# First sharpening: its last group is split one tile sooner, and its end turns the first sharpened rows and splits the logits' weights

## The chip, the cores and the metric

One core of a Trainium2 chip runs the whole program. The metric is the device time of one execution in microseconds. Engines are TensorE (PE), VectorE (DVE), ScalarE (ACT), GpSimd (POOL) and SyncE (SP); transfers are issued from the queues of SyncE (with every transposing one) and of GpSimd.

## The reference

x is [2048, 512], adj [2048, 2048]. Four graph layers follow each other, each on the normalised, rectified x, and each is added to x. The change lies in the second layer, which is

```
R = (S + I) / row sums          # S = adj
Xf = Xa = X ; Z = 0
for s in 0, 1:
    logits = (Xa W1) W2 (Xa W3)^T
    A  = softmax over each row's largest logits that hold 0.9 of the mass
    Xf = R Xf ; Xa = A Xa
    Z  = Z + Xf U1[s] + Xa U2[s]
out = layernorm(X + Z) * gamma + beta
```

The kernel computes the logits of the next step from the new Xa with one matrix made of W1, W2 and W3 (w_qk, 0.5 MB). It multiplies both Xf and Xa by the weights of this step and of the next before the second product with A ("weight products").

## The kernel before

The program is a row of stages. `stage` (line 100) builds one: five instruction streams, one for each engine, tied by semaphores, and all engines meet in a barrier before the next stage. Within a stage the order on each engine is written out by hand. This case is about two neighbours: `sharpen` with the tag _s0 (about 836 to 1217 us in the trace) and `reproject` (1218 to 1437).

**`sharpen`, tag _s0, the direct form.** The 16 tiles of 128 rows go in four groups of four. `room` is one buffer of 16384 floats per partition, of which each half holds a group: tiles 8 to 11 lie in the lower half, tiles 12 to 15 in the upper. For a group VectorE finds each row's threshold (`group`, from line 1550 on) and ends with one pass a tile that clears what is under it (line 1635); after each pass it raises y_done. Then, for each tile t:

- ScalarE writes the high float16 half of the row, y_hi (`high_part`, line 1300). There is one buffer y_hi, so it waits until the turn of tile t-1 has landed and VectorE has made tile t-1's low part.
- VectorE writes the rest, y_lo (`low_part`, line 1504), also one buffer.
- SyncE turns both by transposing transfers (`turn`, lines 1181 and 1184): yT_hi has two buffers, yT_lo one. The high turn of t waits for product t-2, the low turn for product t-1.
- TensorE multiplies (`multiply`): 32 matmuls with yT_hi (line 1243) and 16 with yT_lo (line 1246), into two PSUM tiles xo_ps.
- ScalarE takes the sum out (`out_tile`, lines 1310 and 1313), POOL makes its low half (line 1438), and SyncE sends both halves to the tensors rows_xa_hi and rows_xa_lo (`send`, lines 1190 and 1191).

SyncE's order is turn(t), send(t-2) for t from 0 to 15, then send(14), send(15). ScalarE's order at the end is, in `group_direct(3)`: high_part(8), (9), (10), (11) with out_tile(8), (9), (10) one behind and side units of R Xf (`unit_out`) between them, then out_tile(11). Then `last_group`: high_part(12), high_part(13), out_tile(12), high_part(14), out_tile(13), high_part(15), out_tile(14), out_tile(15). VectorE does low_part(8) to (11) within group 3, goes through the small steps that give the row scales rz and the worst value (lines 1646 to 1685), and only then low_part(12) to (15).

POOL, before its part of the last group, reduces the worst value over the partitions (line 1458) and issues three loads for the next stage (line 1461) into the freed lower half of room: two weight matrices of 1 MB each (w32) and w_qk (0.5 MB). After the barrier a branch on the value `missed` decides whether `sharpen_full` and `load_ahead` run; here they are jumped over.

**`reproject`.** Rows of Xa and Xf come turned from memory in chunks of four tiles: `load(i)` issues, on SyncE, a turn of rows_xa_hi, rows_xa_lo, rows_xf_hi and rows_xf_lo (line 2128). Chunks 0 and 1 are issued at once. ScalarE splits w_qk (line 2182) and the two loaded weights (line 2184) into high halves, VectorE makes the low halves (line 2210, three passes, w_qk's first). POOL loads each of the other two weights (line 2156) when VectorE is done with the one in whose place it goes. TensorE computes the factors of chunk 0 (m_q and m_k, line 2288, 24 matmuls, when the Xa rows and w_qk's halves are there). Then for each tile follow the base product (lines 2311 and 2295, 26 matmuls, from turned Xf and Xa rows and the first two weights), m_zf (12) and m_za (12), which need the other two weights split (lines 2188 and 2210).

Of the kernel before, what the change touches and what calls it, by code (L numbers as in the profile page):

```python
# [1092 lines left out]
def sharpen(nc, sem, tag, dims, qk, x_hi, x_lo, new, rounds, room, missed, lost, beside, ahead):  # L1093
# [10 lines left out]

    N, D, NT = dims
# [15 lines left out]
    with Memory(nc) as m:  # L1121
# [40 lines left out]
        ahead_in = sem(f"ahead_in{tag}")  # L1162
# [10 lines left out]
        def _(sp):  # L1173
# [90 lines left out]
        def _(act):  # L1264
# [66 lines left out]
            def group_direct(q):  # L1331
                for j in range(G):
# [7 lines left out]
                    if q and j:  # L1340
                        out_tile(t - 1)
# [4 lines left out]
                unit_out(unit_at(q, G - 1), group_units[q][G - 1])  # L1346
# [82 lines left out]
        def _(pool):  # L1429
# [25 lines left out]
            for q in range(NG + 1):  # L1455
                if q == NG:
# [3 lines left out]
                    for to, source in ahead:  # L1460
# [10 lines left out]
            if ahead:  # L1471
                pool.wait_ge(ahead_in, 16 * len(ahead))

        @block.vector
        def _(dve):
# [74 lines left out]
            def group(q):  # L1550
# [505 lines left out]
def load_ahead(nc, sem, tag, pairs):  # L2056

    got = sem(f"ahead{tag}")
    with nc.Block() as block:
        @block.sync  # L2060
        def _(sp):
            for to, source in pairs:
                sp.dma_start(to, source).then_inc(got, 16)
            sp.wait_ge(got, 16 * len(pairs))


def sharpen_all(nc, tag, size, qk, xa, new, quick_rounds, room, missed, lost, beside, ahead=()):
# [3 lines left out]
    with nc.If(again > 0):  # L2071
        stage(nc, sharpen_full, tag + "full", size, qk, *xa, new, ROUNDS, room)
        if ahead:
            stage(nc, load_ahead, tag, ahead)


def weight_places(room, DT, D):

    w32 = room[:, 0:2 * DT * D].rearrange("p (b n) -> p b n", b=2)
    return w32, room[:, 4096:5120]  # L2080


def reproject(nc, sem, dims, keep, qk, x_hi, x_lo, f_rows, a_rows, weights, room, part, z_rows, base, adj, A8, to, sums, dinv,
# [12 lines left out]
    w32, wqk32 = weight_places(room, DT, D)  # L2096
# [3 lines left out]
    wqk_hi, wqk_lo = (room[:, 5120 + 512 * i:5632 + 512 * i].bitcast(F16) for i in range(2))  # L2100
    z_hi, z_lo = (room[:, 6144 + 512 * i:6656 + 512 * i].bitcast(F16).rearrange("p (b n) -> p b n", b=2) for i in range(2))
    b_out = room[:, 7168:8192].rearrange("p (b n) -> p b n", b=2)
    with Memory(nc) as m:
        turned = m.sb("m_turned", [P, 2, 2, 2 * DT, CH * P], F16)
        id_up = m.sb("m_id_up", [P, P], F16)
# [724 lines left out]
```

## Time and profile before

| | |
|---|---|
| median of 3 runs | 2543.24 us (2543.17 to 2545.43) |
| profiled execution, its own time | 2547.53 us |
| its span in the trace | 2545.7 us |
| TensorE busy | 1802.9 us, 71% |
| VectorE busy | 1748.6 us, 69% |
| ScalarE busy | 1026.8 us, 40% |
| POOL busy | 146.5 us, 6% |
| mean granted clock of TensorE | 0.865 of full |

Times in the rows are microseconds from the start of the span. A row of the timeline is: start, duration, engine, line of the code, operation, what it writes and reads, how many are merged (x32), and in brackets how long the engine was idle before it and what released it. An engine name with a q (SPq, POOLq) is its queue issuing; the duration is that of issuing, not of the transfer. The trace calls room by the name of the tensor it lies in, AT. "DMA to landing" is the time from issue to the semaphore. The granted clock is 1.00 at 2.4 GHz and 0.50 at 1.2 GHz.

### The profile page before, as it was taken

The page shows a single profiled execution, that of the slowest core. Times are in us where ns is not written, and L with a number is a line of the kernel's source. Part 1 is how long each engine was busy: PE and PEld are TensorE (multiplying, and loading weights), DVE is VectorE, ACT ScalarE, POOL GpSimd, SP SyncE. Part 2 cuts the span into 40 slices and gives each one's busy share as a digit, 9 for nine tenths or more (in the row PEclk, how much of TensorE's full clock was granted, in tenths as well). Part 3 has the DMA queues.
Part 4 walks back from the last instruction along what each step waited for, and adds up shares of the span by engine and source line. Part 5 has one row for each costly group of instructions (what it writes and reads, how often), then busy time and mean ns, then how long its engine had stood idle before and what let it go on. Part 6 is the DMA issues. An engine that isn't in the chain of part 4 may idle for free. (4 is left out here: it accounts for less than half of the span.)

```text
span 2545.7 us, 30847 instructions
## 1 busy us (share of the span) xinstructions
PE 1802.9 (71%) x10790; PEld 1065.3 (42%) x10802; DVE 1748.6 (69%) x4093; ACT 1026.8 (40%) x1298; POOL 146.5 (6%) x178
## 2 busy tenths in 40 slices
PE   3968888885676978898599875290744433099998
PEld 2658878884233433343244454150322211044443
DVE  4668999985654589882333289999999973921441
ACT  2568989885662222322211251441605220311220
POOL 1000000000000121111011010000000002100000
PEclk9979999997888989999799987595866767599999
DMA  6610111113110013346855212220402227100001
GB/s 213 248 59 26 25 29 25 25 29 116 59 42 31 17 39 70 79 91 141 150 163 148 78 19 46 37 50 0 81 13 54 40 50 246 69 17 1 1 1 67
DMA packets 249046, 171.42 MB, mean 67 GB/s; under 512 B 195032, under 2 KB 216408, under 8 KB 245720
## 3 DMA queue, kind: packets, MB, share of 16 engines
q1 hardware_dynamic: 233520, 142.72, 21.1%
q0 software_dynamic: 10960, 25.70, 4.2%
q10 hardware_dynamic: 4448, 1.57, 0.3%
q8 instruction: 57, 0.93, 0.2%
q14 instruction: 61, 0.50, 0.1%
HBM read 77.03 MB, written 50.99 MB: 50 GB/s over the span
## 5 line engine op out<-in xcount | busy, mean ns | idle before, releaser
L1243 PE MATMUL xo_ps_s<-xs,yT_hi_s 128*128 128x512 f16 x1024 | 238.7, 394 | 274.0 <-DMA yT_hi_s<-y_hi_s 274.0
L586 PE MATMUL acc<-VB,A 128*128 x2048 | 376.5, 254 | 75.7 <-DVE off L553 73.4
L586 PE MATMUL acc<-VB,off 128*128 x2048 | 374.7, 255 | 0.0
L461 ACT ACTIVATE step<-A,d_step 128x1024 bf16<-128x1024 f32 x256 | 275.0, 1141 | 36.9 <-DVE A L551 36.0
L1243 PEld LDWEIGHTS xo_ps_s<-xs,yT_hi_s 128*128 128x128 f16 x1024 | 102.6, 101 | 403.8 <-issue 241.9
L586 PEld LDWEIGHTS acc<-VB,A 128*128 128x128 bf16 x2048 | 206.8, 101 | 92.8 <-issue 54.9
L586 PEld LDWEIGHTS acc<-VB,off 128*128 128x128 bf16 x2048 | 203.4, 99 | 2.8
L1511 DVE SCALAR_TENSOR_TENSOR work_s<-AT,mid_i_s 128x2048 f16<-128x2048 f32 x84 | 192.9, 2346 | 0.0
L1064 PE MATMUL o_ps_l<-n_x,M 128*128 128x512 f16 x512 | 112.8, 384 | 106.0 <-ACTq L1070 106.0
L551 DVE TENSOR_TENSOR A<-step,AT 128x2048 bf16<-128x2048 bf16 x128 | 156.0, 1219 | 31.2 <-ACT step L461 31.2
L553 DVE TENSOR_TENSOR off<-AT,A 128x2048 bf16<-128x2048 bf16 x128 | 156.8, 1225 | 4.4
L1231 PE MATMUL f_ps_s<-f_in_hi_s,A 128*128 128x256 f16 x512 | 125.2, 290 | 23.9 <-DMA f_in_lo_s<-rows_zf_lo 15.9
L1218 PE MATMUL lg_ps_s<-kh,qs 128*128 128x512 f16 x128 | 60.6, 474 | 91.4 <-ACT AT L1278 83.9
L1231 PE MATMUL f_ps_s<-f_in_lo_s,A 128*128 128x256 f16 x512 | 124.3, 288 | 0.0
L1064 PEld LDWEIGHTS o_ps_l<-n_x,M 128*128 128x128 fp8e4 x512 | 50.6, 99 | 168.2 <-ACTq L1070 106.4
L2613 PE MATMUL q_o<-n_term,A 128*128 128x512 f16 x512 | 114.5, 383 | 3.2 <-PEq L111 3.2
L1246 PE MATMUL xo_ps_s<-xs,yT_lo_s 128*128 128x512 f16 x512 | 115.7, 379 | 0.0
L1231 PE MATMUL f_ps_s<-xs,A 128*128 128x512 f16 x512 | 115.3, 384 | 0.0
L1504 DVE SCALAR_TENSOR_TENSOR y_lo_s<-AT,y_hi_s 128x2048 f16<-128x2048 f32 x32 | 73.7, 2302 | 60.0 <-DMA yT_lo_s<-y_lo_s 48.9
L1286 ACT ACTIVATE wh_mean<-AT,nmid_s 128x2048 fp8e5<-128x2048 f32 x28 | 56.1, 2002 | 127.3 <-DVE nmid_s L1525 127.3
L1293 ACT ACTIVATE work_s<-AT,ntop_s 128x2048 fp8e4<-128x2048 f32 x16 | 32.0, 2002 | 178.2 <-DVEq L1642 177.1
L1278 ACT ACTIVATE AT<-lg_ps_s,npeak_s 128x2048 f32<-128x2048 f32 x32 | 62.5, 1953 | 66.6 <-DVE npeak_s L1498 66.6
(380 smaller groups left out, 3230.0 us busy)
## 6 DMA issues: line engine op xcount, KB each, us to landing
adj_rows<-in_adj SPq DMA_DIRECT2D x16, 1024.0 KB, 5.5
adj<-adj_rows SPq DMA_DIRECT2D x16, 512.0 KB, 2.9
A<-s_rows SPq DMA_DIRECT2D x8, 1024.0 KB, 6.9
AT<-adj POOLq DMA_DIRECT2D x16, 512.0 KB, 4.6
enc<-num SPq DMA_DIRECT2D x16, 260.0 KB, 4.6
enc_in<-enc SPq DMA_DIRECT2D x16, 260.0 KB, 2.7
A<-in_x SPq DMA_DIRECT2D x4, 1024.0 KB, 12.8
xs<-in_x SPq DMA_DIRECT2D x1, 4096.0 KB, 16.4
```

The lines of the kernel that those rows point to most:

```text
L461: nc.scalar.activation(step[:, k % 2, e, :], s_bc[:, b, half * HALF:(half + 1) * HALF], ACT.Sigmoid, bias=keep["d_step"][:, bass.ds(h * NT ...
L551: nc.vector.tensor_tensor(on[:, k % SLOTS], step[:, k % 2], near, ALU.mult).then_inc(on_done, 1)
L553: nc.vector.tensor_tensor(off[:, k % SLOTS], near, on[:, k % SLOTS], ALU.subtract).then_inc(off_ready, 1)
L586: return nc.tensor.matmul(acc[j][:, g, :], (on, off)[g][:, (2 * i + k) % SLOTS, e, bass.ts(j, P)], VB[:, h % 2, 4 * i + 2 * k + e, g].rear ...
L1064: last = nc.tensor.matmul(o_ps[t % 2][:], A_T(k, t), part[:, k, :], start=(k == 0 and s == 0), stop=(k == NT - 1 and s == 1))
L1231: nc.tensor.matmul(f_ps[u % 2][:], A8[:, k, bass.ts(t, P)], part[:, k, :], start=(k == 0 and s == 0), stop=False)
L1243: nc.tensor.matmul(o_ps[b][:], yT_hi[:, b, k, :], x[:, k, :], start=(k == 0 and s == 0), stop=False)
L1246: last = nc.tensor.matmul(o_ps[b][:], yT_lo[:, k, :], x_hi[:, k, :], start=False, stop=(k == NT - 1))
L1278: nc.scalar.activation(rows[:, q % 2, j, :], lg_ps[:], ACT.Exp, bias=npeak[:, j:j + 1], scale=LOGIT_SCALE ** -2, accum_out=Z[:, q % 2, j:j ...
L1504: v.scalar_tensor_tensor(out=y_lo[:], in0=rows[:, t // G % 2, t % G, :], scalar=SPLIT, in1=y_hi[:], op0=ALU.mult, op1=ALU.subtract).then_i ...
L1511: own.did(v.scalar_tensor_tensor(out=half, in0=of[:, j, :], scalar=mid[:, j:j + 1], in1=of[:, j, :], op0=ALU.is_gt, op1=ALU.mult, accum_ou ...
L2613: last = nc.tensor.matmul(o_ps[t % 2][:], A_T(k, t), part[:, k, :], start=(k == 0 and s == 0), stop=(k == NT - 1 and s == len(parts) - 1))
```

## The change

In the sharpening of step 0:

- ScalarE's high_part(12) moves from behind out_tile(11) to ahead of out_tile(10), high_part(13) ahead of out_tile(11), and in the last group each high_part stands two tiles ahead of its output rather than one. VectorE's low_part(12) moves to right behind the last pass of line 1635, ahead of the small steps.
- SyncE, behind turn(15) and send(13), waits for the sends of tiles 0 to 3 and turns the first 512 rows of rows_xa_hi and rows_xa_lo into a place in room's lower half (`first`); the stage's end waits for it.
- ScalarE, behind out_tile(13), waits for the loads and writes w_qk's high half; VectorE writes its low half behind low_part(15).

In reproject these turns, the split of w_qk and the waits for them are gone; chunk 0's Xa rows are read from `first`; the output buffers that lay there have tensors of their own. The branch that is jumped over does the same again for the case that it is taken.

```diff
 def sharpen(...)
@@ block.sync
                 turn(t)
                 if t >= 2:
                     send(t - 2)
+            if ahead:
+                for b in range(2):
+                    sp.wait_ge(sent[b], 96)
+                for to, source in first_rows:
+                    sp.dma_start_transpose(to, source).then_inc(ahead_turned, 16)
             send(NT - 2)
             send(NT - 1)
+            if ahead:
+                sp.wait_ge(ahead_turned, 16 * len(first_rows))
@@ block.scalar
             def group_direct(q):
+                ends = q == NG - 1
                 for j in range(G):
...
                     if q and j:
+                        if ends and j == G - 1:
+                            unit_out(unit_at(q, j), group_units[q][j])
+                            high_part(t + 1)
                         out_tile(t - 1)
...
-                unit_out(unit_at(q, G - 1), group_units[q][G - 1])
+                if ends:
+                    high_part(G * q + 1)
+                else:
+                    unit_out(unit_at(q, G - 1), group_units[q][G - 1])
                 if q:
                     out_tile(G * q - 1)

             def last_group():
                 t = G * (NG - 1)
-                high_part(t)
-                for t in range(t + 1, NT):
+                ahead_by = 2 if direct else 1
+                if not direct:
                     high_part(t)
-                    out_tile(t - 1)
-                out_tile(NT - 1)
+                for t in range(t + ahead_by, NT):
+                    high_part(t)
+                    out_tile(t - ahead_by)
+                if ahead:
+                    act.wait_ge(ahead_in, 16 * len(pairs))
+                    nc.scalar.activation(w_high_to, whole_w, ACT.Copy, scale=U_SPLIT).then_inc(ahead_high, 1)
+                for t in range(NT - ahead_by, NT):
+                    out_tile(t)
@@ block.vector, group(q), behind the passes of line 1635
+                elif q == NG - 1:
+                    low_part(G * q)
@@ block.vector, end
-            for j in range(G):
+            for j in range(1 if direct else 0, G):
                 low_part(G * (NG - 1) + j)
+            if ahead:
+                dve.wait_ge(ahead_high, 1)
+                v.scalar_tensor_tensor(out=w_low_to, in0=whole_w, scalar=U_SPLIT, in1=w_high_to, op0=ALU.mult,
+                                       op1=ALU.subtract).then_inc(ahead_low, 1)
+                dve.wait_ge(ahead_low, 1)
 def reproject(...)
@@ block.sync
-                for s, (parts, done) in ((1, (a_rows, a_turned)), (0, (f_rows, f_turned))):
+                for s, (parts, done) in ((1, (a_rows, a_turned)), (0, (f_rows, f_turned)))[i == 0:]:
@@ block.scalar
-            nc.scalar.activation(wqk_hi, wqk32, ACT.Copy, scale=U_SPLIT).then_inc(qk_high, 1)
@@ block.vector
-            dve.wait_ge(qk_high, 1)
-            low(wqk_lo, wqk32, wqk_hi).then_inc(qk_low, 1)
@@ block.tensor
+            def rows_of(i, s):
+                return first if i == 0 and s == 1 else turned[:, i % 2, s]
...
-                pe.wait_ge(a_turned[i], 32)
+                if i:
+                    pe.wait_ge(a_turned[i], 32)
...
-            pe.wait_ge(qk_low, 1)
             factors(0)
```

## Rows read from the trace of the kernel before

**Rows 1.** The page, part 1: busy time of each engine.
```profile
PE 1802.9 (71%) x10790; PEld 1065.3 (42%) x10802; DVE 1748.6 (69%) x4093; ACT 1026.8 (40%) x1298; POOL 146.5 (6%) x178
```

**Rows 2.** Timeline (start us, us, engine, line, operation), products of tiles 11 to 15.
```profile
1152.84 3.62 PE L1246 MATMUL xo_ps_s<-xs,yT_lo_s 128*128 128x512 f16 x16
...
1164.73 5.71 PE L1243 MATMUL xo_ps_s<-xs,yT_hi_s 128*128 128x512 f16 x13 [8.27 <-DMA yT_hi_s<-y_hi_s]
...
1179.29 7.07 PE L1243 MATMUL xo_ps_s<-xs,yT_hi_s 128*128 128x512 f16 x32 [1.09 <-DMA yT_hi_s<-y_hi_s]
...
1206.91 3.62 PE L1246 MATMUL xo_ps_s<-xs,yT_lo_s 128*128 128x512 f16 x16
...
1213.54 0.43 SPq L1191 DMA_DIRECT2D rows_xa_lo<-xo_lo_s  x1
```

**Rows 3.** Timeline, what feeds those products: VectorE, ScalarE and SyncE's queue.
```profile
1140.43 2.34 DVE L1635 SCALAR_TENSOR_TENSOR AT<-AT,top_end_s 128x2048 f32<-128x2048 f32 x1
...
1146.17 1.96 SPq L1184 DMA_TRANSPOSE yT_lo_s<-y_lo_s  x1
...
1147.95 3.01 DVE L1635 SCALAR_TENSOR_TENSOR AT<-AT,top_end_s 128x2048 f32<-128x2048 f32 x1
...
1155.78 0.16 DVE L1685 TENSOR_REDUCE worst_row_s<-worst_s 128x1 f32<-128x4 f32 x1
...
1157.75 1.89 ACT L1300 ACTIVATE y_hi_s<-AT 128x2048 f16<-128x2048 f32 x1
```

**Rows 4.** Timeline, the loads ahead and the turn issued beside them.
```profile
1164.85 0.38 POOL L1458 PARTITION_ALL_REDUCE worst_row_s<-worst_row_s  x1 [5.77 <-issue]
...
1165.11 1.71 POOL L1461 DMA_DIRECT2D AT<-in_L_gnn_U  x2
...
1166.60 7.75 SPq L1181 DMA_TRANSPOSE yT_hi_s<-y_hi_s  x1
```

**Rows 5.** By tile, DMA landing times: yT_hi_s (1095:1215), AT (1160:1200), m_turned (1210:1260).
```profile
DMA to landing us min/median/max: 4.3/4.4/12.6
...
DMA to landing us min/median/max: 6.8/9.3/10.9
...
DMA to landing us min/median/max: 4.7/11.3/17.6
```

**Rows 6.** Windows of 1 us: length, busy of PE, PEld, DVE, ACT, POOL, clock, DMA, GB/s.
```profile
1160.00:1161.00 1.00, 0.00 (x0) 0.00 (x0) 1.00 (x1) 0.00 (x0) 0.00 (x0) 0.74 0.10 21
1170.00:1171.00 1.00, 1.00 (x5) 0.37 (x3) 0.00 (x0) 0.00 (x0) 0.00 (x0) 0.64 1.03 385
```

**Rows 7.** Timeline, the start of the stage of weight products.
```profile
1218.27 1.06 ACT L2182 ACTIVATE AT<-AT 128x1024 f16<-128x1024 f32 x1 [6.36 <-PEq L111]
...
1218.27 2.68 SPq L2128 DMA_TRANSPOSE m_turned<-rows_xa_hi  x1
...
1221.63 5.63 DVE L2210 SCALAR_TENSOR_TENSOR AT<-AT 128x1024 f16<-128x1024 f32 x3 [24.98 <-issue]
...
1225.36 0.94 POOL L2156 DMA_DIRECT2D AT<-in_L_gnn_U  x1 [6.45 <-DVE AT L2210]
...
1227.17 5.20 PE L2288 MATMUL m_q<-m_turned,AT 128*128 128x512 f16 x12 [16.64 <-DMA m_turned<-rows_xa_lo]
...
1227.57 0.76 POOL L2156 DMA_DIRECT2D AT<-in_L_gnn_U  x1 [1.26 <-DVE AT L2210]
...
1244.33 1.91 ACT L2188 ACTIVATE AT<-AT 128x2048 f16<-128x2048 f32 x1 [6.94 <-DMA AT<-in_L_gnn_U]
...
1244.33 1.03 PE L2311 MATMUL m_base<-xs,m_id_up 128*128 128x512 f16 x2 [9.37 <-DMA m_turned<-rows_xf_lo]
...
1246.28 2.29 DVE L2210 SCALAR_TENSOR_TENSOR AT<-AT 128x2048 f16<-128x2048 f32 x1 [6.56 <-ACT AT L2188]
...
1252.36 2.75 PE L2295 MATMUL m_zf<-AT,m_turned 128*128 128x512 f16 x12
```

More of the change, by code:

```diff
@@ L1161, in sharpen @@
         hi_turned, lo_turned = ([sem(f"{n}_turned{i}{tag}") for i in range(2)] for n in ("hi", "lo"))
-        ahead_in = sem(f"ahead_in{tag}")
+        ahead_in, ahead_turned, ahead_high, ahead_low = (sem(f"ahead_{n}{tag}") for n in ("in", "turned", "high", "low"))
+        pairs, (whole_w, w_high_to, w_low_to), first_rows = ahead if ahead else ((), (None,) * 3, ())
         block = m.block()
@@ L1459, in _ @@
                     pool.wait_ge(lo_done, G * (NG - 1) + 1)
-                    for to, source in ahead:
+                    for to, source in pairs:
                         pool.dma_start(to, source).then_inc(ahead_in, 16)
@@ L1471, in _ @@
             if ahead:
-                pool.wait_ge(ahead_in, 16 * len(ahead))
+                pool.wait_ge(ahead_in, 16 * len(pairs))
         @block.vector
@@ L2053, in _, with load_ahead @@
                 do(v.tensor_scalar(missed[:], worst_row[:], 0.0, None, ALU.is_gt))
-def load_ahead(nc, sem, tag, pairs):
-    got = sem(f"ahead{tag}")
+def load_ahead(nc, sem, tag, pairs, split, first_rows):
+    got, high = sem(f"ahead{tag}"), sem(f"split{tag}")
+    whole, w_high, w_low = split
     with nc.Block() as block:
@@ L2063, in _ @@
                 sp.dma_start(to, source).then_inc(got, 16)
-            sp.wait_ge(got, 16 * len(pairs))
+            for to, source in first_rows:
+                sp.dma_start_transpose(to, source).then_inc(got, 16)
+            sp.wait_ge(got, 16 * (len(pairs) + len(first_rows)))
+        @block.scalar
+        def _(act):
+            act.wait_ge(got, 16 * (len(pairs) + len(first_rows)))
+            nc.scalar.activation(w_high, whole, ACT.Copy, scale=U_SPLIT).then_inc(high, 1)
+        @block.vector
+        def _(dve):
+            dve.wait_ge(high, 1)
+            nc.vector.scalar_tensor_tensor(out=w_low, in0=whole, scalar=U_SPLIT, in1=w_high, op0=ALU.mult,
+                                           op1=ALU.subtract).then_inc(high, 1)
+            dve.wait_ge(high, 2)
 def sharpen_all(nc, tag, size, qk, xa, new, quick_rounds, room, missed, lost, beside, ahead=()):
@@ L2073, in sharpen_all @@
         if ahead:
-            stage(nc, load_ahead, tag, ahead)
+            stage(nc, load_ahead, tag, *ahead)
 def weight_places(room, DT, D):
     w32 = room[:, 0:2 * DT * D].rearrange("p (b n) -> p b n", b=2)
-    return w32, room[:, 4096:5120]
+    wqk = room[:, 4096:5120], room[:, 5120:5632].bitcast(F16), room[:, 5632:6144].bitcast(F16)
+    return w32, wqk, room[:, 6144:8192].bitcast(F16).rearrange("p (c n) -> p c n", c=2 * DT)
 def reproject(nc, sem, dims, keep, qk, x_hi, x_lo, f_rows, a_rows, weights, room, part, z_rows, base, adj, A8, to, sums, dinv,
@@ L2095, in reproject @@
     qs, kh, kl = qk
-    w32, wqk32 = weight_places(room, DT, D)
+    w32, (_, wqk_hi, wqk_lo), first = weight_places(room, DT, D)
     w_hi, w_lo = (room[:, 4096 * i:4096 * i + 4096].bitcast(F16).rearrange("p (i n) -> p i n", i=NW) for i in (2, 3))
@@ L2287, in factors @@
                         for k, (a, w) in enumerate(((0, wqk_hi), (DT, wqk_hi), (0, wqk_lo))):
-                            last = nc.tensor.matmul(ps[:], w[:, bass.ts(n * DT + c, P)], turned[:, i % 2, 1, a + c, :],
+                            last = nc.tensor.matmul(ps[:], w[:, bass.ts(n * DT + c, P)], rows_of(i, 1)[:, a + c, :],
                                                     start=(c == 0 and k == 0), stop=(c == DT - 1 and k == 2))
@@ L2294, in product @@
                     for k, (a, w) in enumerate(passes):
-                        last = nc.tensor.matmul(ps[:], turned[:, t // CH % 2, s, a + c, bass.ts(t % CH, P)], w[:, n, bass.ts(c, D)],
+                        last = nc.tensor.matmul(ps[:], rows_of(t // CH, s)[:, a + c, bass.ts(t % CH, P)], w[:, n, bass.ts(c, D)],
                                                 start=(start and c == 0 and k == 0), stop=(stop and c == DT - 1 and k == 2))
```

16 lines of the change are left out of this document (8 added, 8 removed).

## The prediction

> **What bounds the kernel now.** I read the page first, then the timeline of the last 80 us of the first sharpening and of the first 40 us of the stage behind it, then the landing times of the transfers in both, then the granted clock in windows of 1 us. On the page TensorE is busy for 71% of the span [rows 1]: it sets the pace nearly everywhere, and a gap of TensorE in a stage whose other engines have nothing left to do is time of the kernel. The change works on two such places.
>
> The first is the end of the sharpening. The second half of tile 11's product ends at 1152.84 + 3.62 = 1156.46, that of tile 15 at 1206.91 + 3.62 = 1210.53 [rows 2]: 54.1 us for four products. A high half of 32 matmuls takes 7.07 us and a low half of 16 takes 3.62 [rows 2], so each further matmul is (7.07 - 3.62) / 16 = 0.216 us, a product of 48 is 10.36 and four are 41.5. So 12.6 us are lost there: 8.27 us of waiting for the turned high half of tile 12, 1.09 for that of tile 13 [rows 2], and 3.2 mostly by the clock. TensorE's granted clock goes from full to half between 1160 and 1161, some 4.2 us after it fell idle, and comes back between 1170 and 1171, 6 us after work began again [rows 6]; 12 matmuls at half clock took 5.20 us (0.43 each), against 2.75 for 12 at full clock [rows 7].
>
> The second is the start of the weight products. TensorE waits until 1227.17 for the first turned rows, is done with both factors some 8 us later, waits again from 1234.96 to 1244.33 for the turned feature rows, and starts the third product at 1252.36 [rows 7].
>
> **Part 1: the last group, one tile sooner.** Before, ScalarE writes tile 12's high half at 1157.75, behind the output of tile 11, though the row was ready when VectorE's first pass ended at 1140.43 + 2.34 = 1142.8 [rows 3]. Now it stands ahead of the output of tile 10. ScalarE is free then, so it runs at 1142.9 to 1144.8. Its turn is queued on SyncE behind the low turn of tile 11 (issued at 1146.17, 1.96 us long [rows 3]) and the two sends of tile 9 (about 1.5 us), so it is issued near 1149.7 and lands 4.4 us later [rows 5], at 1154.1, before product 11 ends. The low part of tile 12 moves into VectorE's chain behind the last pass (1147.95 + 3.01 = 1151.0 [rows 3]) and takes 2.3 us like the pass at 1246.28 [rows 7]; what is queued behind it, the row scales and the worst value, comes 2.3 us later, at 1155.8 + 2.3 = 1158.1 [rows 3]. The scales are next wanted by the output of tile 12, at 1166 or later. The worst value is wanted by POOL, which gets to it only after tile 11's low output near 1159.1 (its reduction starts at 1164.85 after 5.77 us of idle time [rows 4]). That cover is 0.9 us thick; beyond it each us would move the loads ahead by as much. I price this at nothing.
>
> So product 12 follows product 11 at once and ends at 1166.6. The high turn of tile 13 goes out near 1160, before the loads, and lands near 1164.3, so product 13's high half runs from 1166.6 to 1173.6. Its **low turn** must wait for the end of product 12 (one buffer) and is issued at about 1166.85. That is where the gain is partly given back. The loads ahead (2.5 MB) are issued from 1165.11 to 1167.4 as before, and in the kernel before it was the high turn of tile 13, issued at 1166.60, that met them: its issue took 7.75 us [rows 4] and it landed after 12.6 us, where 4.4 is usual [rows 5]. Now the low turn comes a quarter of a microsecond later than that one and meets the same loads. Bounds of its landing: 4.4 us (no collision) and 17.6 (the longest turn beside loads, in the next stage [rows 5]); I take 12.6, the row that stands at the same place against the same loads. It lands at 1179.4, TensorE stands for 5.8 us, over 4.2, so the clock falls and 12 matmuls cost 0.21 us more each, 2.5. Lost: 5.8 + 2.5 = 8.3 instead of 12.6. From there each turn lands before its product wants it (tile 14's low turn near 1190 against 1192, tile 15's near 1200 against 1202). Part 1 brings **4.3 us**, between 12.6 and, with 17.6, a loss of 0.8.
>
> **Part 2: the turns of the first rows at the sharpening's end.** They are issued behind the send of tile 13, near 1199, in front of the sends of tiles 14 and 15. Before, the same pair was issued at 1218.27 and TensorE had it at 1227.17, 8.9 us later [rows 7]. So it lands near 1208, while product 15 runs until 1206; the last send is issued 3 us behind that product (before: 1213.54 against 1210.53 [rows 2]), near 1209. The pair is hidden with about 1 us to spare. Of SyncE's queue only tile 14's send is held, and no one waits for that. I take nothing; the bound is in the slower rival.
>
> **Part 3: the weights split sooner.** One ScalarE pass of 1.06 us and one VectorE pass of about 1.1 (the three passes at 1221.63 take 5.63, two of them 2.29 [rows 7]) move into the sharpening. There ScalarE and VectorE stand idle between tile outputs, so they cost nothing; the wait for the loads (10.9 us at most [rows 5], over by 1178) stands in front of ScalarE's outputs of tiles 14 and 15, which are wanted from 1195.
>
> **Part 4: the start of the weight products,** in the old times. TensorE starts its factors near 1219, or 1221.6 if it is as late as VectorE, instead of 1227.17. The feature rows take the place of the first pair on the queue, so they land near 1227.2 rather than at 1244.33, and the first base product runs from about 1229 to 1235. Then the next limit stands: the third product waits for the two loaded weights. Their loads hang on VectorE's splits. VectorE's first pass starts at 1221.63, 2.3 us after the ScalarE pass it needs was over [rows 7]. I take that start as fixed and drop one pass: the second split ends at 1221.63 + 2 x 2.29 = 1226.2, and the second load goes out 1.3 us sooner than 1227.57. Before, it landed at 1244.33 [rows 7], 16.8 us after issue. With the same length it lands at 1243.0, and ScalarE's and VectorE's passes bring the third product to 1247.3 instead of 1252.36, 5.1 us sooner. TensorE has been idle for over 10 us then, so 12 matmuls take 5.20 and not 2.75. Part 4 brings 5.1 - 2.5 = **2.6 us**. Bounds: 1.2, if the feature rows land only with that load, and 8.4, if the load takes 10.9 us as the loads ahead did [rows 5]. I take 2.6, as turns are queued beside these loads as before.
>
> The Trainium skill (Runtime: NRT & Kernel Launch, "Instruction fetch mechanics") has a reason why VectorE's start would not move: a taken branch out of the fetched window costs a fetch before work goes on, and the skipped repair code lies right before this stage. By that rule the gain of part 4 is 2.6; were the start free, VectorE would begin near 1220.2, and it would be 4.1.
>
> **Sum.** The profiled execution: 2547.5 - 4.3 - 2.6 = 2540.6. The median of the runs is 4.3 us lower, 2543.24, so I forecast 2543.2 - 6.9 = **2536.3 us**. Everything behind these places shifts as a whole: the rest of the weight products is paced by TensorE.
>
> **Rivals.**
> A, no collision: the low turn of tile 13 lands in time, and all 12.6 us are won: 12.6 + 2.6 = 15.2, 2528.0 us. For it: far fewer bytes than the loads. Against it: the turn at 1166.60 [rows 4]. The Trainium skill (DMA: Bandwidth & Descriptors, "Queues, rings and completion order") says that an engine takes turns between the queues packet by packet; by that rule a small turn would get its share beside the loads and this rival would hold. The landing of 12.6 us speaks against it. Chance 0.12.
> B, the weights of the next stage land sooner (10.9 us after issue): 4.3 + 8.4 = 12.7, 2530.5 us. For it: one turn pair less in the queue. Against it: turns are still queued on it. Chance 0.13.
> C, the low turn is held for 17.6 us: -0.8 + 2.6 = 1.8, 2541.4 us. For it: turns were held that long beside loads. Chance 0.18.
> D, slower: the two turns of first rows hold the last send. If each takes 17.6 us from its issue (the second near 1201.5), they land at 1219, the send behind them at about 1220, where it landed near 1215.5 before. That is 4.5 us later and no gain of part 1, less 2.6: +1.9, 2545.1 us. It decides once the pair lands later than 1209, and makes the kernel slower from about 1216. Against it: no loads run beside the pair. Chance 0.05.
> That the change does nothing of what it says is hardly possible, as the order of the work is fixed in the program; unknown effects elsewhere get 0.04.
>
> **Chances and range.** The forecast has 0.48, about 2534 to 2539. A measurement of this kernel can tell about 0.2% (5.1 us) from no change. Faster by more: 0.44 of the forecast, A, B and 0.02 of C, 0.71. Within: 0.04 + 0.16 + 0.03 and 0.01 of the unknown, 0.24. Slower by more: 0.05 (the far end of D and the unknown). The range goes from A to C, 2528.0 to 2541.5; it leaves out D, the unknown and the far halves of A and C.
>
> **What would show it.** Part 1: y_hi of tile 12 near 1143, product 12 at 1156.3 without a wait, and a wait of TensorE of some 6 us inside product 13, before its low half; product 15 ends near 1206. Part 2: the last send within 3.2 us of product 15's end. Part 4: factors within 4 us of the stage's start, base before 1230 (old times), and a wait of over 10 us for the split weights before the third product. I am wrong if that wait inside product 13 is missing or over 8 us, or if the loads of the next stage take other than 15 to 18 us.

## The result

The changed kernel takes **2531.57 us** (median of 5 runs, 2528.14 to 2536.47), the kernel before 2543.61 us in the runs beside them: a ratio of 0.9947 with a 95% interval of 0.9929 to 0.9965. In a later series of runs, beside other versions, it took 2528.71 us against 2546.36: 0.9932 (0.9919 to 0.9944). So it is faster by 12.0 us in one series and 17.7 in the other; both intervals lie clear of 1, though the gain is well under 2%. The first time lies within the stated range, 4.7 us under the forecast of 2536.3 and within 1.1 us of rival B.

The profiled execution took 2528.14 us, the shortest of the five. Two lines of its page:

```profile
span 2526.4 us, 30848 instructions
...
PE 1796.1 (71%) x10790; PEld 1060.0 (42%) x10802; DVE 1748.9 (69%) x4093; ACT 1028.0 (41%) x1298; POOL 147.6 (6%) x178
```

The end of the sharpening in the timeline of the changed kernel (up to here this execution runs 2.07 us ahead of the one of before; all of that is in the attention stage, which the change doesn't touch). These lines answer to [rows 2 to 4]:

```profile
1138.35 2.34 DVE L1657 SCALAR_TENSOR_TENSOR AT<-AT,top_end_s 128x2048 f32<-128x2048 f32 x1
...
1140.79 1.91 ACT L1309 ACTIVATE y_hi_s<-AT 128x2048 f16<-128x2048 f32 x1 [5.74 <-DVEq L1661]
...
1149.14 2.29 DVE L1526 SCALAR_TENSOR_TENSOR y_lo_s<-AT,y_hi_s 128x2048 f16<-128x2048 f32 x1 [0.26 <-DVE AT L1657]
...
1150.76 3.62 PE L1255 MATMUL xo_ps_s<-xs,yT_lo_s 128*128 128x512 f16 x16
...
1154.21 7.07 PE L1252 MATMUL xo_ps_s<-xs,yT_hi_s 128*128 128x512 f16 x32
...
1163.11 0.38 POOL L1480 PARTITION_ALL_REDUCE worst_row_s<-worst_row_s  x1 [6.11 <-issue]
...
1163.37 1.71 POOL L1483 DMA_DIRECT2D AT<-in_L_gnn_U  x2
...
1164.58 7.07 PE L1252 MATMUL xo_ps_s<-xs,yT_hi_s 128*128 128x512 f16 x32
...
1164.82 6.97 SPq L1186 DMA_TRANSPOSE yT_lo_s<-y_lo_s  x1
...
1175.74 5.14 PE L1255 MATMUL xo_ps_s<-xs,yT_lo_s 128*128 128x512 f16 x16 [4.10 <-DMA yT_lo_s<-y_lo_s]
...
1176.96 2.14 POOL L1460 TENSOR_TENSOR xo_lo_s<-xo_s,xo_hi_s 128x512 f16<-128x512 f32 x1 [11.33 <-issue]
...
1197.98 3.62 PE L1255 MATMUL xo_ps_s<-xs,yT_lo_s 128*128 128x512 f16 x16
...
1204.62 0.43 SPq L1193 DMA_DIRECT2D rows_xa_lo<-xo_lo_s  x1
```

Tile 12's high half is written at 1140.79, as soon as VectorE's first pass is over, and product 12 (1154.21) follows product 11 (1150.76 + 3.62) at once. The low turn of tile 13, issued at 1164.82, takes 6.97 us to issue, and the low half of product 13 waits 4.10 us for it and then takes 5.14 us in place of 3.62. From the end of product 11 (1154.38) to that of product 15 (1201.60) are **47.2 us, where it was 54.1** [rows 2]. The last send goes out 3.0 us behind product 15, as before: the two turns of first rows (issued at 1195.1 and 1197.0) hold nothing. The landing times by tile, of yT_lo_s from 1140 to 1205, then the windows of 1 us (columns as in [rows 6]), where the clock falls with the wait and where it comes back in the next stage:

```profile
DMA to landing us min/median/max: 4.3/4.3/10.9
...
1175.00:1176.00 1.00, 0.26 (x1) 0.13 (x2) 0.21 (x1) 0.00 (x0) 0.00 (x0) 0.71 1.15 349
...
1223.00:1224.00 1.00, 1.00 (x5) 0.42 (x4) 0.00 (x0) 0.00 (x0) 0.00 (x0) 0.89 1.65 262
```

The start of the weight products, answering to [rows 7]:

```profile
1212.87 4.49 DVE L2254 SCALAR_TENSOR_TENSOR AT<-AT 128x2048 f16<-128x2048 f32 x2 [23.88 <-issue]
...
1213.15 2.29 PE L2334 MATMUL m_q<-AT 128*128 128x512 f16 x5 [11.55 <-issue]
...
1215.46 0.94 POOL L2201 DMA_DIRECT2D AT<-in_L_gnn_U  x1 [5.46 <-DVE AT L2254]
...
1217.67 0.76 POOL L2201 DMA_DIRECT2D AT<-in_L_gnn_U  x1 [1.26 <-DVE AT L2254]
...
1218.08 3.17 PE L2334 MATMUL m_q<-AT 128*128 128x512 f16 x7 [2.64 <-issue]
...
1224.71 0.59 PE L2356 MATMUL m_base<-xs,m_id_up 128*128 128x512 f16 x2
...
1227.65 1.91 ACT L2232 ACTIVATE AT<-AT 128x2048 f16<-128x2048 f32 x1 [0.34 <-DMA AT<-in_L_gnn_U]
...
1231.95 2.76 PE L2341 MATMUL m_zf<-AT,m_turned 128*128 128x512 f16 x12 [1.46 <-DVE AT L2254]
```

TensorE's first matmul starts at 1213.15, and in the middle of the factors it stands for 2.64 us with nothing to wait for ("issue"). The base product starts at 1224.71 without a wait. The second load is issued at 1217.67 and landed 10.0 us later, ScalarE is ready for it just then (0.34 us), and m_zf starts at 1231.95, when the second split is done. The barrier before this stage and the one behind it, as events on VectorE's queue, in the kernel before (first two lines):

```profile
L111 DVEq EVENT_SEMAPHORE  x1: 21/21/21, 1217.2 to 1217.2; - x1
...
L111 DVEq EVENT_SEMAPHORE  x1: 21/21/21, 1437.7 to 1437.7; - x1
```

and in the changed kernel:

```profile
L111 DVEq EVENT_SEMAPHORE  x1: 21/21/21, 1208.3 to 1208.3; - x1
...
L111 DVEq EVENT_SEMAPHORE  x1: 21/21/21, 1417.3 to 1417.3; - x1
```

The stage took 220.5 us and takes **209.0**. The two places make 6.9 + 11.5 = 18.4 us of the 19.3 between the two spans (the attention stage adds 2.1, and the other stages take 1.2 back). That is more than the medians show (12.0 in the same series), since one profile of each kernel was compared: the changed kernel's is its shortest execution, and that of the kernel before, 2547.53 us, lies above its median. Which part of the 18.4 us belongs to the change was the first thing to clear up.

### The profile page after: what moved, and what is told of

It reads as the page before. It is cut to its first block and busy times, and to the rows that moved or that the text cites. A ratio compares the mean times of both kernels' runs of the same rounds, so it can differ in the third digit from the quotient of the medians.

```text
span 2526.4 us, 30848 instructions
## 1 busy us (share of the span) xinstructions
PE 1796.1 (71%) x10790; PEld 1060.0 (42%) x10802; DVE 1748.9 (69%) x4093; ACT 1028.0 (41%) x1298; POOL 147.6 (6%) x178
## 6 DMA issues: line engine op xcount, KB each, us to landing
A<-in_x SPq DMA_DIRECT2D x4, 1024.0 KB, 12.6
xs<-in_x SPq DMA_DIRECT2D x1, 4096.0 KB, 16.4
```

## The experiments

"Four products" is the time from the end of product 11 to that of product 15; "stage" is from barrier to barrier around the weight products; times "after the barrier" count from its event on VectorE's queue. Medians are compared within one series of runs. The ratio beside them rests on all runs of the series and not on the two medians; the two can differ by some 2 us.

**The last group alone.** The kernel before, with the part of the change in `group_direct`, `last_group` and low_part(12), nothing else:

```diff
+                        if ends and j == G - 1:
+                            unit_out(unit_at(q, j), group_units[q][j])
+                            high_part(t + 1)
                         out_tile(t - 1)
...
+                elif q == NG - 1:
+                    low_part(G * q)
```

> The kernel before with the new order of the last group alone (high parts two tiles ahead, low part of tile 12 sooner); the next stage as before. Theory (the two places are independent and add up): the sharpening gets about 6.9 us shorter, as in the changed kernel (four products from 1156.5 to 1210.5 before, 54.1 us, against 47.2 after), TensorE stands once inside product 13, for 4 to 6 us, and the weight products begin as before (m_za of the first tile ends 39.4 us after the stage's first operation): 2543.6 - 6.9 = 2536.7 us. Rival (the gain of the next stage comes from the last group's order too, since transfers meet it at another time): the weight products get shorter as well, under 2533 us.

Measured: 2536.06 us against 2545.04, ratio 0.9974 (0.9963 to 0.9986). Four products take 47.5 us. In its timeline, the low half of product 13 with its wait and, in the next stage, the second load, ScalarE's passes over both weights and the base product:

```profile
1179.44 5.13 PE L1246 MATMUL xo_ps_s<-xs,yT_lo_s 128*128 128x512 f16 x16 [4.39 <-DMA yT_lo_s<-y_lo_s]
...
1222.42 0.75 POOL L2168 DMA_DIRECT2D AT<-in_L_gnn_U  x1 [1.26 <-DVE AT L2222]
...
1230.75 3.70 ACT L2200 ACTIVATE AT<-AT 128x2048 f16<-128x2048 f32 x2
...
1233.18 0.60 PE L2323 MATMUL m_base<-xs,m_id_up 128*128 128x512 f16 x2 [2.96 <-DMA m_turned<-rows_xf_lo]
...
1240.49 2.75 PE L2307 MATMUL m_zf<-AT,m_turned 128*128 128x512 f16 x12
```

ScalarE takes both loaded weights in one go from 1230.75; the second load, issued at 1222.42, landed after 9.3 us by its landing time, and the stage takes 213.8 us. This stage is the same code as before, where the load landed after 16.7 us and the stage took 220.5. So the same code can differ by 6.7 us from one profile to the other, and up to that much of the 11.5 may not be the change's. One profile of each doesn't tell whether chance or the group's new order made the difference; the median stays over the 2533 us under which the rival put it.

**The turns and the split alone.** The changed kernel with the group's order undone:

```diff
-                ahead_by = 2 if direct else 1
-                if not direct:
-                    high_part(t)
+                ahead_by = 1
+                high_part(t)
```

> The changed kernel with the old order of the last group: the turns of the first rows, the split of w_qk and the new place of both remain. Theory: the end of the sharpening takes 54 us as before, with the wait of 8.3 us before product 12, and the next stage gets to the end of its first m_za 11.5 us sooner (27.9 us after its first operation in place of 39.4): 2543.6 - 11.5 = 2532.1 us if the profiled execution of the changed kernel stands for all, or 2543.6 - 5.1 = 2538.5 if what the median of the changed kernel shows (12.0 in all, of which 6.9 are the group's) is the usual size. Rival (the turns hold the last sends): the last send comes more than 3.3 us behind the end of product 15 and over half of the gain is lost.

Measured: 2537.31 us against 2545.04, ratio 0.9978 (0.9968 to 0.9988). Four products take 54.9 us, with the old waits of 8.28 and 1.96 us; the stage takes 211.2 us. The last send goes out 3.0 us behind product 15 (1212.75 against 1209.74), so the turns cost nothing here. The first product that needs the other two weights took longer in this profile:

```profile
1240.63 4.45 PE L2331 MATMUL m_zf<-AT,m_turned 128*128 128x512 f16 x12 [2.03 <-DVE AT L2244]
```

After a wait of 2.03 us these 12 matmuls took 4.45 us, at a granted clock of 0.50 for the most part (windows 1241 to 1244), in place of 2.76 in the changed kernel; that and 0.5 us of later start are the 2.2 us between 211.2 and 209.0. By the medians the group's order gives 9.0 us and this part 7.7, together 16.7; by the ratios 6.6 and 5.6, together 12.2. The changed kernel's own gain in its two series was 12.0 and 17.7 by the medians, 13.5 and 17.3 by the ratios. So the parts add up within what the series differ by.

**No loads beside the turns.** The changed kernel without the two loads of 1 MB at the end of the sharpening. This kernel leaves out the load of the base product's weights, so its output isn't the reference's:

```diff
-                    for to, source in pairs:
+                    for to, source in pairs[2:]:
                         pool.dma_start(to, source).then_inc(ahead_in, 16)
```

> The changed kernel without the two loads of 1 MB at the end of the sharpening (w_qk's load stays), so the first two weights of the weight products aren't loaded and the base product isn't the reference's. Theory (the wait inside product 13 is the low turn held by these loads): its 4.1 us and the slow clock's 1.5 are gone, the four products take 41.5 us, the kernel about 5.6 us less than the changed one. Rival (the turn of the low half is late because it is issued late, whatever runs beside it): the wait inside product 13 stays at 3 us or more.

Measured: 2522.77 us against 2545.04. The low turn of tile 13 and the low half of product 13:

```profile
1166.66 3.40 SPq L1186 DMA_TRANSPOSE yT_lo_s<-y_lo_s  x1
...
1173.33 3.62 PE L1255 MATMUL xo_ps_s<-xs,yT_lo_s 128*128 128x512 f16 x16
```

No wait, four products in 41.4 us, just four times 10.36: 5.8 us less than in the changed kernel, where 5.6 were expected. This shows that the wait in product 13 comes from the loads.

**The turned pair again.** The changed kernel, with the turns of the first Xa rows issued again in the stage of weight products, behind those of the Xf rows:

```diff
-                for s, (parts, done) in (...)[i == 0:]:
+                for s, (parts, done) in (...)[::-1 if i == 0 else 1]:
```

> The changed kernel, but the weight products' stage issues the turns of its first Xa rows again, behind those of the Xf rows; nothing reads them. The queue carries as many turns as before. Theory (the second load of weights landed after 10.0 us in place of 16.8 since one pair of turns fewer is queued beside it): it lands 15 to 18 us after its issue again, m_zf waits for it, and the stage's start loses 4 to 6 us against the changed kernel. Rival (the landing depends on where the loads fall within the row of turns): it lands within 12 us as in the changed kernel and the time changes by under 1.5 us.

Measured: 2529.32 us; stage 209.2 us, second load landed after 9.9 us. The load still landed within 12 us, so the theory (fewer turns beside the loads let them land sooner) fell.

**The kernel before, again,** for a second profile, unchanged.

> The kernel before once more, for a second profile. Theory (the second load's landing 16.8 us after its issue was chance): the stage of weight products takes about 213.8 us as in the kernel with the group's order alone, not 220.5, and that load lands within 11 us. Rival (the last group's old order makes it late): 220.5 us again.

Measured: 2545.90 us against 2546.36 in its series. Its start of the stage:

```profile
1229.31 0.76 POOL L2156 DMA_DIRECT2D AT<-in_L_gnn_U  x1 [1.26 <-DVE AT L2210]
...
1242.39 1.91 ACT L2188 ACTIVATE AT<-AT 128x2048 f16<-128x2048 f32 x1 [2.97 <-DMA AT<-in_L_gnn_U]
...
1243.26 1.04 PE L2311 MATMUL m_base<-xs,m_id_up 128*128 128x512 f16 x2 [6.28 <-DMA m_turned<-rows_xf_lo]
```

The second load lands 13.1 us after its issue, the fourth turn (rows_xf_lo) keeps TensorE until 1243.26, and the stage takes 217.5 us. So the stage took 220.5 and 217.5 us in the two profiles of the kernel before, and 213.8 with the same code behind the group's new order: it varies, and both the loads and the fourth turn vary with it. The theory's 213.8 us and 11 us were not met, nor the rival's 220.5. Four products took 56.2 us in this one.

**The changed kernel, again.**

> The changed kernel once more, beside the others. Theory (its gain is 6.7 us in the sharpening and 4.8 in the weight products, whose start in the kernel with the group's order alone took 4.8 us more; the 6.7 us more in the profiled execution of the kernel before were a late landing of that execution): 11.5 us under the kernel before, the stages 374.9 and 209.0 us as in its first profile. Rival (the stage of weight products gained 11.5 us by the change and the other profiles are the odd ones): over 15 us under the kernel before.

Measured: 2528.71 us against 2546.36, 17.65 less; four products 47.4 us, stage 208.9 us. The theory's 11.5 us is too little; the rival's number, over 15, is met. The two profiles of this series account for it: 56.2 - 47.4 = 8.8 us in the four products and 217.5 - 208.9 = 8.6 in the stage, 17.4 in all. In seven other profiles with both the turns and the split in the sharpening the stage took 208.9 to 209.4 us; the eighth is the 211.2 above. With w_qk's split still in the stage it took 213.8, 217.5 and 220.5. Executions of the changed kernel range from 2525.87 to 2536.47 us all the same, and what the longer ones lose no profile shows.

**Which part makes the landing sure?** Two kernels, each the changed one with one half taken back. First, the split stays in the sharpening and the first rows are turned in the next stage:

```diff
-                return first if i == 0 and s == 1 else turned[:, i % 2, s]
+                return turned[:, i % 2, s]
```

> The changed kernel, but the first rows are turned in the stage of weight products as before (four turns, Xa's first); the split of w_qk stays in the sharpening, so the loads go out some 0.9 us sooner than before, as in the changed kernel. Theory (TensorE's start hangs on the turns: it waits for Xa's rows until about 10.5 us after the barrier and for Xf's, the fourth turn, which are caught by the loads): base begins 20 us or more after the barrier, the stage takes 213 to 218 us, 4 to 9 more than the changed kernel's 209.0, all but 1 us of the stage's gain is that of the turns. Rival (the loads' moment decides, 0.9 us sooner lets them land 10 us after issue): the stage takes 211 us or less.

Second, the turns stay in the sharpening and w_qk is split in the next stage:

```diff
+            nc.scalar.activation(wqk_hi, wqk32, ACT.Copy, scale=U_SPLIT).then_inc(qk_high, 1)
             for i in range(2):
...
+            low(wqk_lo, wqk32, wqk_hi).then_inc(qk_low, 1)
```

> The changed kernel, but w_qk is split in the stage of weight products as before; the turns of the first rows stay in the sharpening. Theory (as above): TensorE's factors wait for the split only (about 5.6 us after the barrier in place of 4.9), base begins within 19 us of the barrier, m_zf about 1 us later than in the changed kernel (24.7 in place of 23.7 us after it), the stage takes about 210 us. Rival: 213 us or more, the loads landing late again.

Measured: 2533.93 us (ratio 0.9953, 0.994 to 0.9966) and 2538.36 us (0.997, 0.9959 to 0.9982), both against 2546.42; stages 214.1 and 218.0 us. The split alone (second load, ScalarE's passes, and base product, which waits for the fourth turn):

```profile
1218.82 0.76 POOL L2194 DMA_DIRECT2D AT<-in_L_gnn_U  x1 [1.26 <-DVE AT L2247]
...
1228.21 3.70 ACT L2225 ACTIVATE AT<-AT 128x2048 f16<-128x2048 f32 x2
...
1230.87 0.90 PE L2348 MATMUL m_base<-xs,m_id_up 128*128 128x512 f16 x2 [3.19 <-DMA m_turned<-rows_xf_lo]
```

The turns alone (second load, base product, the wait for the load, m_zf):

```profile
1220.62 0.75 POOL L2193 DMA_DIRECT2D AT<-in_L_gnn_U  x1 [1.26 <-DVE AT L2247]
...
1226.71 0.59 PE L2352 MATMUL m_base<-xs,m_id_up 128*128 128x512 f16 x2
...
1235.87 1.91 ACT L2225 ACTIVATE AT<-AT 128x2048 f16<-128x2048 f32 x1 [4.53 <-DMA AT<-in_L_gnn_U]
...
1240.16 5.30 PE L2336 MATMUL m_zf<-AT,m_turned 128*128 128x512 f16 x12 [7.68 <-DVE AT L2247]
```

With the split alone the loads come in time but the base product starts 21.5 us after the barrier, as theory one had it. With the turns alone the base product starts after 16.5, but the second load lands 15.2 us after its issue and m_zf waits 7.68 us for it; that was the rival's number, not the theory's. With one half alone the stage takes 214.1 or 218.0 us, which is within what it took before (213.8 to 220.5): the turns remove the wait for the fourth turn, and the split goes with loads that land in time. One of the eight executions of the kernel with the turns alone took 3867 us; it is left out of the ratio and what it was is not known.

In 13 profiles (all but the next one) the stage's second load was issued 10.4 to 10.5 us after the barrier four times (w_qk split there) and landed after 16.7, 13.1, 9.3 and 15.2 us, and 9.3 to 9.6 us after it nine times (w_qk split before) and landed after 9.7 to 10.5. (The 8.2 and 7.2 to 7.4 us in the expectation below are the moments of the first load.) To see whether the moment alone does it, four memsets on POOL were put ahead of each load of the changed kernel:

```diff
                 pool.wait_ge(w_low, i + 1)
+                for k in range(4):
+                    nc.gpsimd.memset(idle[:, 4 * i + k, :], 0.0)
```

> The changed kernel with four small memsets on POOL ahead of each of the two loads in the stage of weight products, so that these go out about 1 us later, as in the kernel before, and nothing else moves. Theory (the moment of the loads decides how long they are held: issued 8.2 us after the barrier the second load landed after 16.7, 13.1, 9.3 and 15.2 us in four profiles, issued at 7.2 to 7.4 after about 10 in all): the second load lands after 13 us or more, m_zf waits for it, the stage takes 213 us or more, the median is 3 to 8 us over the changed kernel's 2528.7. Rival (something else of the w_qk split in that stage makes them late, the moment doesn't): the second load lands within 11 us and the stage takes 210 us, the median within 1.5 us of the changed kernel's.

Measured: 2532.79 us against 2546.73; the second load's issue and its use:

```profile
1220.61 0.76 POOL L2204 DMA_DIRECT2D AT<-in_L_gnn_U  x1
...
1230.53 1.91 ACT L2235 ACTIVATE AT<-AT 128x2048 f16<-128x2048 f32 x1 [0.97 <-DMA AT<-in_L_gnn_U]
```

It was issued 9.6 us after the barrier, hardly later than without the memsets, and landed in 9.9. The delay didn't come about, so this run tells nothing of the moment; it is one more profile of the changed kernel (stage 209.2 us).

**Loads apart.** The changed kernel with the three loads of the sharpening's end issued one by one on POOL:

```diff
-                    for to, source in pairs:
+                    for to, source in pairs[:1]:
                         pool.dma_start(to, source).then_inc(ahead_in, 16)
...
                         out_low(G * (q - 1) + j - 1)
+                    if q == NG and j and ahead and j < len(pairs):
+                        to, source = pairs[j]
+                        pool.dma_start(to, source).then_inc(ahead_in, 16)
```

> The changed kernel with the three loads at the sharpening's end issued one by one: the first where all three stood, the second behind tile 12's low output, the third (w_qk) behind tile 13's. Theory (2.5 MB at once hold the low turn of tile 13 for 11 us; turns have 2.5 to 3 us to spare, and a single load of 1 MB moves in about 3): the wait inside product 13 falls from 4.1 us to under 1, the slow clock with it, the four last products take 41.5 to 43 us in place of 47.2, the kernel 4 to 5.6 us less than the changed one, as without the loads. Rival (a turn waits for any load that is under way until all of it has landed): two or three turns are held, each for 3 to 5 us, and the four products take 46 us or more.

Measured: 2533.63 us against 2546.36, no better than the changed kernel's 2528.71, though four products take 43.9 us. The second of the loads goes out only at:

```profile
1176.00 1.21 POOL L1460 TENSOR_TENSOR xo_lo_s<-xo_s,xo_hi_s 128x512 f16<-128x512 f32 x1 [9.72 <-issue]
...
1177.17 0.94 POOL L1491 DMA_DIRECT2D AT<-in_L_gnn_U  x1
```

since POOL, behind its reduction and the first load, does tile 12's low part only at 1176.00. Two low halves wait for their turns, 0.34 and 1.10 us, and a high half 0.48. So neither side was met: the four products are near the theory's 43 us, the kernel isn't 4 us shorter. The times of this version spread over 14 us, and the profile doesn't show why.

**Loads first.** The three loads together, ahead of POOL's reduction:

```diff
-                    pool.wait_ge(worst_ready, 1)
-                    nc.gpsimd.partition_all_reduce(...)
                     pool.wait_ge(lo_done, G * (NG - 1) + 1)
                     for to, source in pairs:
                         pool.dma_start(to, source).then_inc(ahead_in, 16)
+                    pool.wait_ge(worst_ready, 1)
+                    nc.gpsimd.partition_all_reduce(...)
```

> The changed kernel with the three loads together, but ahead of POOL's reduction, so some 6 us sooner (issued near 1157 to 1159.5 in place of 1163.4 to 1165.6). Theory (it is a matter of when the loads move, 2.9 us after their issue for 8 us): they meet the high turn of tile 13, issued near 1158, whose product wants it at 1164.6; if it gets away first, the loads are over near 1168, the low turn of tile 13 lands near 1170 and nothing waits; if it is caught, product 13 waits as a whole until about 1171, 6 us. Rival (the loads cost TensorE the same wherever they stand): 4 to 6 us of waiting and the time of the changed kernel within 1.5 us.

Measured: 2532.76 us. The loads, the turn that met them, and its product:

```profile
1158.04 1.56 POOL L1481 DMA_DIRECT2D AT<-in_L_gnn_U  x2
...
1159.11 8.71 SPq L1183 DMA_TRANSPOSE yT_hi_s<-y_hi_s  x1
...
1172.20 9.98 PE L1252 MATMUL xo_ps_s<-xs,yT_hi_s 128*128 128x512 f16 x32 [6.36 <-DMA yT_hi_s<-y_hi_s]
```

Now the high turn of tile 13 is caught, and the whole product waits 6.36 us and its high half takes 9.98 us in place of 7.07: four products 50.9 us. Three turns show the same hold, then: the high one of tile 13 in the old order, its low one in the new, and its high one again here.

**Loads on SyncE's queue.** POOL issues none; SyncE issues each load behind a high turn:

```diff
                 sp.dma_start_transpose(yT_hi[:, t % 2], y_hi[:]).then_inc(hi_turned[t % 2], 16)
+                if ahead and NT - G <= t < NT - 1:
+                    to, source = (pairs[2], pairs[0], pairs[1])[t - (NT - G)]
+                    sp.wait_ge(lo_done, G * (NG - 1) + 1)
+                    sp.dma_start(to, source).then_inc(ahead_in, 16)
```

> The changed kernel with its three loads at the sharpening's end issued one by one on SyncE's own queue, each behind the high turn of a tile (w_qk behind tile 12's, the weights behind tile 13's and 14's), where no turn is wanted for 5 us; POOL issues none. Theory (a turn is held by loads of the other queue that are under way when it is issued; in one queue, and this early, they are over before the next turn): no wait over 0.5 us in the last four products, which take 41.5 to 42.5 us in place of 47.2, the stage about 369 us in place of 374.9, the kernel about 5.5 us less than the changed one. Rival (bytes of loads cost the turns the same in any queue): a low turn is late by 1 us or more in at least two products, 44 us or more for the four.

Measured: 2524.83 us against 2546.42, ratio 0.9922 (0.9905 to 0.994), the fastest that computes everything. A load, the low turn behind it and the product:

```profile
1161.82 1.12 SPq L1187 DMA_DIRECT2D AT<-in_L_gnn_U  x1
...
1166.70 1.77 SPq L1190 DMA_TRANSPOSE yT_lo_s<-y_lo_s  x1
...
1172.31 1.07 SPq L1187 DMA_DIRECT2D AT<-in_L_gnn_U  x1
...
1177.06 1.78 SPq L1190 DMA_TRANSPOSE yT_lo_s<-y_lo_s  x1
```

No product waits, the low turns take 1.8 us to issue, and four products take 41.4 us, the whole of the 12.6 us that were lost there before. The run moves three things at once: the loads are on another queue, one by one, and 4.8 us ahead of the next low turn, where on POOL a turn followed them within 1.5 us. Which of these does it was not separated. Against the changed kernel in the series before it, by way of their ratios, it gains about 0.1%; the intervals overlap, so that the whole kernel is faster is not shown, while the waits are gone in its profile.

## Why the prediction was right, and where it was not

**Part 1, the last group: mechanism right, two terms mis-sized.** The high half at 1142.9 in old times (measured 1140.79 + 2.07 = 1142.86), product 12 without a wait, the low turn of tile 13 held by the loads and the wait inside product 13 came as forecast. The low turn landed after 10.9 us, not the 12.6 of the turn at the same place before: the wait is 4.1 us, not 5.8, and the clock's cost 1.5, not 2.5. The prediction took the clock to fall because the wait would be over 4.2 us. It fell after 4.10 us here and after 2.03 us in the kernel with the turns and the split alone, so the 4.2 us of [rows 6] are not a condition for it. The part brought 6.9 us instead of 4.3 in these two profiles (four products took 47.3 to 47.5 us in five other profiles with this order and POOL's three loads where they were, 49.2 in a sixth; 54.1, 54.9 and 56.2 with the old order).

**Part 2, the turns, and part 3, the split: right.** Each turn of first rows landed 4.6 us after its issue; the last send stands 3.0 us behind product 15 as before. ScalarE's and VectorE's passes (1182.17 to 1183.21, 1187.57 to 1188.79) hold no product: from 1180.72 on each follows the one before without a wait. Rival D is out.

**Part 4: wrong in its size, by the step "With the same length it lands at 1243.0".** The 16.8 us of the second load were taken from one execution as if they belonged to the place. It was the latest of four such landings (9.3 to 16.7), and in the changed kernel it is 10.0, near rival B's 10.9. The prediction had named a landing outside 15 to 18 us as a sign that it is wrong, and so, for this part, it is. The reason that B gave, one pair of turns fewer in the queue, isn't it: with the pair put back the landing stayed. A second step missed the other way: the factors were to take 8 us and the base product to start near 1229, which is 11.8 us after the barrier. The factors took from 1213.15 to 1224.7, since TensorE stood 2.64 us in the middle and ran at half clock until 1223, and the base product started 16.4 us after the barrier. It cost nothing, as the split weights were the later condition anyway, but of the wait of over 10 us before m_zf 1.46 were left. The clock had come back by then, so the 2.5 us that the prediction charged for m_zf were not paid either (2.76 us for 12 matmuls). Instead of 2.6 us the part brought 11.5 and 8.5 us against the two profiles of the kernel before (220.5 and 217.5), and 4.8 against the kernel with the group's order alone (213.8).

The start of VectorE came out as taken: 4.57 us after the barrier, 4.43 before, though the pass it waits for was gone. By the Trainium skill (Runtime: NRT & Kernel Launch, "Instruction fetch mechanics") a taken branch out of the fetched window costs a fetch; VectorE's start fits that, and TensorE's first matmul, 4.85 us after the barrier with nothing to wait for, does too. ScalarE and SyncE, though, begin 1.1 us after the same barrier (1218.27 in [rows 7], after 1217.2). No run removed the branch, so the reason for the late starts stays open.

**Rival A** (the turn gets its share beside the loads) fell: the turn landed only 10.9 us after its issue, where 4.3 is the usual. Without the big loads the wait was gone and 5.8 us with it, where the rival had put 8.3. By the rule of the Trainium skill (DMA: Bandwidth & Descriptors, "Queues, rings and completion order") that an engine takes turns between the queues packet by packet, the prediction expected a small turn to get its share. The measured landing decides against that, and much of the hold shows in the issuing already: 6.97 us, where tile 12's low turn took 1.67.

The forecast lay 4.7 us high since both sizes were taken too long: two transfers' lengths, each read off one execution. That the first series' 2531.57 us fell inside the range is in part luck. In the later series the same kernel gained 17.7 us, more than the 15.2 of the fastest rival, and part 4 brought 2 to 9 us more than its term.

## What to carry to other kernels

The length of a transfer that meets others is a spread, not a number: where one profile is all there is, its longest landing should be an end of the range. A large load should be issued where no small, urgent transfer follows within its time; here one load at a time on the urgent queue itself, well ahead of the next urgent transfer, left no wait. Where a stage's start waits for two things that come late together, a change that speeds only one shows little: with either half of this one the stage took 214.1 or 218.0 us, and 209 with both.

## What the runs showed of the hardware

- Three loads of 2.5 MB together, issued on POOL, held a turn that SyncE issued 1.1 to 1.5 us after the first of them for 6.8 to 8.7 us in the issuing queue, high turn or low; it landed 10.9 to 13.4 us after its issue, in 11 profiles. Loads of 1 MB issued on SyncE's own queue 4.8 us ahead of a turn held it not at all (1.77 and 1.78 us to issue).
- POOL's reduction over the partitions costs its engine far more than the 0.38 us of its row: POOL is idle for 5.8 to 6.5 us before it (9.8 where the three loads are issued right ahead of it), and the next ordinary operation came 7.0 us after it where no load followed (loads on SyncE's queue: 1172.37 against 1165.38, with its input ready at 1168.7). Behind a small load it was 8.6 us from the end of that load's issue (no loads beside the turns: 1174.60 against 1165.27 + 0.74), and in the changed kernel, behind three loads, 11.3.
- TensorE stood for 1.9 to 3.2 us after its fifth matmul of the stage, waiting for nothing that the profile shows, in all ten profiles where the stage's first rows were there at its start.

What stays open: why the second load lands late in some executions when w_qk is split in the same stage. The three late landings (13.1, 15.2 and 16.7 us) are all of profiles where it is issued 1 us later, but so is one that took 9.3, and the run meant to move the moment alone failed to move it.
